# A four-layer graph network: layer 3 in groups of six columns, with partial gather signals, row products on ScalarE and flat scans

### Which function is being tuned?

```python
h = relu(edge_feat @ W1 + b1)                       # 32 -> 64
w_000, w_011, w_101, w_110 = split((h @ W2 + b2).reshape(e, 4, 8, 8))
s_e, v_e = s[src], v[src]                           # 8 scalars, 8 vectors of 3
sh0, sh1 = edge_sh[:, 0], edge_sh[:, 1:4]
m0 = 0.25 * (einsum('ei,eio->eo', s_e * sh0, w_000)
             + 3**-0.5 * einsum('eim,em,eio->eo', v_e, sh1, w_110))
m1 = 0.25 * (einsum('ei,em,eio->eom', s_e, sh1, w_011)
             + einsum('eim,eio->eom', v_e * sh0, w_101))
out = segment_sum(concat(m0, m1), dst) + self_interaction(s, v)
```

### Which lines change?

Only layer 3 changes. A block is eight groups of six columns and one of four; three parts of three groups have a gather signal each. ScalarE multiplies each column's row by its sh0 (`l3_mix`), copies the unscaled scalars beside it, and brings sh1 and the scan mask to PSUM once a block. VectorE makes the dot product per part and frees the rows after the third. Messages and scanned sums lie by feature; the scans run over six features at once, each block's carry is added to its first column, and ScalarE turns the scanned sums back to rows. The rows of `w_mlp2` for the dot product now come ahead of those for the scalars. Index loads wait for `rows_free`.

```diff
-GT = 4
+GT = 6
-SCANS = 3
+NPART = 3
+PG = NG // NPART
+GROUPS = [range(g * GT, min(T, (g + 1) * GT)) for g in range(NG)]
+PARTS = [range(k * PG * GT, min(T, (k + 1) * PG * GT)) for k in range(NPART)]
+SF = 6
+DOT, RAW, VEC, MIX = 0, 5 * MUL, 2 * MUL, 6 * MUL
...
-        l3_msg = [take(T * F, T, F) for _ in range(2)]
+        l3_msg = [take(T * F, F, T) for _ in range(2)]
+        l3_scanned = [take(T * F, F, T) for _ in range(2)]
...
+                free = (L["rows_free"], b + 1) if L is L3 else (L["gathered"][s], turn * (16 * T))
...
+                    done = [PART_GATHERED[k][s] for k in range(NPART) for _ in PARTS[k]]
+                    gather_block(3, L3, l3_rows, l3_idx, i, s, done)
...
+            def mix_part(i, k):
...
+                act.wait_ge(PART_GATHERED[k][s], (i + 1) * (16 * len(cols)))
+                for t in cols:
+                    act.activation(l3_mix[s][:, t, MUL:RAW], l3_rows[s][:, t, :], ACT.Copy, scale=l3_sh[s][:, t, 0:1])
+                act.activation(l3_mix[s][:, cols.start:cols.stop, RAW:MIX], l3_rows[s][:, cols.start:cols.stop, 0:MUL], ACT.Copy)\
+                   .then_inc(L3["mixed"], 1)
+            def bring_near3(i, s, coming=True, ended=True):
+                b = 2 * i + s
+                act.wait_ge(L3["block_done"], b + 2)
+                if coming:
+                    last = act.activation(l3_sh_near, l3_sh[s][:, :, 1:4], ACT.Copy)
+                if ended:
+                    mask = cont[:, bass.ds(b * T - T + 1, T - 1)]
+                    last = act.activation(l3_goes_on[:, :, 1:T], bc(mask, [P, SF, T - 1], 1), ACT.Copy)
+                last.then_inc(L3["near_ready"], 1)
+            def turn_sums3(i, s):
+                act.wait_ge(L3["scanned"], 2 * i + s + 1)
+                act.wait_ge(L3["stored"][s], i * 16)
+                for fs in (slice(0, F // 2), slice(F // 2, F)):
+                    last = act.activation(l3_sums[s][:, :, fs], l3_scanned[s][:, fs, :].rearrange("p f t -> p t f"), ACT.Copy)
+                last.then_inc(L3["sums_ready"], 1)
+            def act_turn(i, first=False, final=False):
+                for k in range(2 * NPART):
+                    s = k // NPART
+                    for n in range(k * PG + 2, k * PG + PG + 2):
+                        if not (final and n >= PER_TURN):
+                            relu(i, n)
+                    if not (final and k == 2 * NPART - 1):
+                        mix_part(i, k + 1)
+                    if k % NPART == 1 and not (first and s == 0):
+                        turn_sums3(i - 1 + s, 1 - s)
+                    if k % NPART == NPART - 1:
+                        bring_near3(i + s, 1 - s, not (final and s == 1))
...
+                    shared = ht % 2
+                    order = ([2, 0, 1], [1, 2, 0]) if shared else (range(ht), range(ht))
...
+                            if shared and half and u == ht - 1:
+                                pe.wait_ge(L3["middle_done"], i * (2 * NG - 2) + n - n // NG + 1)
...
-                    ins = v.tensor_tensor_scan(l3_sums[s][:, :, f], cont[:, bass.ds((2 * i + s) * T, T)], l3_msg[s][:, :, f],
-                                               l3_carry[:, f:f + 1], ALU.mult, ALU.add)
+            def take_carry(i, s):
+                v.wait_ge(L3["stored"][s], i * 16)
+                first = l3_msg[s][:, :, 0]
+                run(v.scalar_tensor_tensor(first, l3_scanned[1 - s][:, :, T - 1], cont[:, bass.ds((2 * i + s) * T, 1)], first,
+                                           ALU.mult, ALU.add))
+            def scan(i, s, f):
+                fs = slice(f, min(f + SF, F))
+                ins = v.tensor_tensor_scan(flat(l3_scanned[s][:, fs, :]), flat(l3_goes_on[:, 0:fs.stop - f, :]),
+                                           flat(l3_msg[s][:, fs, :]), 0.0, ALU.mult, ALU.add)
...
-                v.wait_ge(L3["gathered"][s], i * (16 * T) + 16 * T)
-                v.wait_ge(L3["sh_ready"][s], i + 1)
-                v.tensor_tensor(l3_scal[s][:, :, 0:MUL], rows[:, :, 0:MUL], sh[:, :, 0:1].to_broadcast([P, T, MUL]), ALU.mult)
-                v.tensor_tensor(l3_vec[s], rows[:, :, MUL:F], sh[:, :, 0:1].to_broadcast([P, T, 3 * MUL]), ALU.mult)
+                v.wait_ge(L3["near_ready"], b + 1)
+                if before:
+                    take_carry(*before)
+                for k, part in enumerate(PARTS):
+                    cs = slice(part.start, part.stop)
+                    v.wait_ge(L3["mixed"], b * NPART + k + 1)
+                    ins = v.tensor_tensor(l3_dot[:, cs], rows[:, cs, MUL:F].rearrange("p t (i m) -> p t i m", m=3),
+                                          bc(l3_sh_near[:, cs, :], [P, len(part), MUL, 3], 2), ALU.mult)
+                    if k < NPART - 1:
+                        run(ins)
+                    else:
+                        ins.then_inc(L3["rows_free"], 1)
...
+                    run(v.tensor_reduce(mix[:, cs, DOT:DOT + MUL], l3_dot[:, cs], AX.X, ALU.add))
+                    for g in range(k * PG, k * PG + PG):
...
+                        v.tensor_tensor(p0, w[:, :, 0:2 * MM].rearrange("p t (o i) -> p t o i", i=2 * MUL),
+                                        bc(mix[:, cols, DOT:DOT + 2 * MUL], [P, size, MUL, 2 * MUL], 2), ALU.mult)
...
-                ins.then_inc(L3["rows_free"], 1)
-                v.wait_ge(L3["rows_free"], 2 * i + s + 3)
+                ins.then_inc(L3["block_done"], 1)
```

More of the change, by code:

```diff
@@ L56 @@
 TABLES_STORED = [16, 16 * (1 + LSTEPS), 16 * (1 + 3 * LSTEPS), 16 * (1 + 4 * LSTEPS)]
-assert EP >= N_EDGES + P and C % T == 0 and NB % RING == 0 and C % (2 * KB) == 0 and J % (2 * LT) == 0 and T % GT == 0 and CUTS[-1] == T
+assert EP >= N_EDGES + P and C % T == 0 and NB % RING == 0 and C % (2 * KB) == 0 and J % (2 * LT) == 0 and CUTS[-1] == T
+assert all(len(cols) % 2 == 0 for cols in GROUPS) and NG == NPART * PG
 EDGE_PARTS = {"src": (0, 1), "dst": (1, 2), "edge_weight": (2, 3), "edge_attr4": (3, 7), "edge_attr3": (7, 7 + HF)}
@@ L256, in build @@
         at[0] = 0
-        l3_scal = [take(T * 2 * MUL, T, 2 * MUL) for _ in range(2)]
+        l3_dot = take(T * 3 * MUL, T, MUL, 3)
         assert at[0] <= at_free
@@ L269, in build @@
         l3_p1 = take(4 * GT * MM, 4, GT * MM)
-        l3_vec = [take(T * 3 * MUL, T, 3 * MUL) for _ in range(2)]
-        l3_dot = [take(T * 3 * MUL, T, MUL, 3) for _ in range(2)]
+        l3_mix = [take(T * MIX, T, MIX) for _ in range(2)]
         l3_red = take(4 * T * MUL, 4, T, MUL)
-        l3_msg = [take(T * F, T, F) for _ in range(2)]
+        l3_msg = [take(T * F, F, T) for _ in range(2)]
+        l3_scanned = [take(T * F, F, T) for _ in range(2)]
         l3_sums = [take(T * F, T, F) for _ in range(2)]
-        l3_carry = take(F)
         at[0] = arena_n - 3 * CHUNK * F
@@ L284, in build @@
         l2_norm = [psum[:, 2 + n, 0:2 * T].rearrange("p (t h) -> p t h", h=2) for n in range(2)]
-        l3_sh_near = [bank[1][:, n, 0:4 * T].rearrange("p (t c) -> p t c", c=4) for n in range(2)]
+        l3_hidden = psum[:, 0, 0:HT * P]
+        l3_sh_near = psum[:, 1, 0:3 * T].rearrange("p (t m) -> p t m", m=3)
+        l3_goes_on = psum[:, 1, 3 * T:3 * T + SF * T].rearrange("p (f t) -> p f t", t=T)
+        l3_w = [psum[:, 2 + 3 * n:5 + 3 * n, :].rearrange("p a b -> p (a b)") for n in range(2)]
         near = [bank[n][:, 0, 0:2 * T].rearrange("p (c t) -> p c t", t=T) for n in range(2)]
@@ L314, in build @@
         Z_LOADED = [sem(f"l2_z_loaded{r}") for r in range(ZRING)]
-        L3 = layer_sems(3, "ones_ready carry_ready bias_loaded h_done h_taken", "edge_loaded mlp_loaded sh_ready w_done w_taken")
+        L3 = layer_sems(3, "ones_ready h_done h_taken mixed near_ready block_done scanned middle_done",
+                        "edge_loaded mlp_loaded w_done w_taken")
+        PART_GATHERED = [[sem(f"l3_part{k}_gathered{s}") for s in range(2)] for k in range(NPART - 1)] + [L3["gathered"]]
         LIN = {m: [sem(f"linear_{m}{s}") for s in range(2)] for m in "staged transposed t_ready done taken".split()}
@@ L339, in z_blocks, with load_edges @@
                 both(last, r, r + lead < ZRING)
-        def load_edges(engine, is_unsorted, to, name, part, done, free=None, count=0):
+        def load_edges(engine, is_unsorted, to, name, part, done, *free):
             with engine.If(is_unsorted == 0):
                 rows = part(given[name])
-                if free:
-                    engine.wait_ge(free, count)
+                for semaphore, count in free:
+                    engine.wait_ge(semaphore, count)
                 engine.dma_start(to, rows).then_inc(done, 16)
@@ L400, in load_idx @@
             def load_idx(L, idx, b, s, turn):
+                free = (L["rows_free"], b + 1) if L is L3 else (L["gathered"][s], turn * (16 * T))
                 load_edges(sp, is_unsorted, idx[s], "src", lambda ap: by_edge(ap)[:, bass.ds(b * T, T), 0],
-                           L["idx_loaded"][s], L["gathered"][s], turn * (16 * T))
```

(149 more changed lines are left out.)

18 lines of the change are left out of this document (8 added, 10 removed).

### Where does the old version spend its time?

How to read it: one execution, slowest core, us unless ns; L and a number is a source line. 1 busy time by engine, 2 the same in 40 slices (tenths; PEclk the granted TensorE clock), 3 DMA queues, 4 the chain that set the end, 5 groups by cost and what they waited for, 6 DMA issues and landing times. The chain is left out here.

```text
span 10023.4 us, 49810 instructions
## 1 busy us (share of the span) xinstructions
PE 2036.8 (20%) x9240; PEld 916.1 (9%) x9240; DVE 5307.2 (53%) x10336; ACT 797.3 (8%) x1238; POOL 7263.3 (72%) x7519
## 2 busy tenths in 40 slices
PE   3300000000000000002000000000006777777772
PEld 2200000000000000002000000000004222222221
DVE  9805211112111111112466666667975999999994
ACT  0000000000000000000000000000552111111110
POOL 6777777776777777777777777774776777777774
PEclk9999999999999999996555555555555555555555
DMA  1352111111221121112233333332531112112111
GB/s 33 14 17 50 35 29 25 29 29 36 55 55 55 55 55 52 47 48 60 73 108 108 105 90 108 108 108 60 197 135 29 40 36 42 38 38 42 38 38 25
DMA packets 410122, 586.82 MB, mean 59 GB/s; under 512 B 224135, under 2 KB 344130, under 8 KB 389335
## 3 DMA queue, kind: packets, MB, share of 16 engines
q0 software_dynamic: 232160, 148.47, 10.6%
q1 hardware_dynamic: 118086, 354.04, 10.4%
q10 hardware_dynamic: 59824, 83.85, 3.3%
HBM read 348.70 MB, written 237.17 MB: 58 GB/s over the span
## 5 line engine op out<-in xcount | busy, mean ns | idle before, releaser
L557 POOL DMA_INDIRECT arena<-tab,arena x4992 | 4720.8, 946 | 1517.9 <-issue 1517.6
L557 POOL DMA_INDIRECT arena<-tab_src,arena x1664 | 1619.7, 973 | 502.3 <-issue 502.3
L944 PE MATMUL psum<-w_mlp,arena 64*128 64x256 f32 x3328 | 1019.4, 711 | 0.0
L1233 DVE TENSOR_TENSOR arena<-arena,psum 128x1664 f32<-128x1664 f32 x32 | 60.4, 1888 | 1774.4 <-DMA arena<-tab,arena 1774.4
L1261 DVE TENSOR_TENSOR_SCAN arena<-psum,arena 128x52 f32<-128x52 f32 x2048 | 482.5, 306 | 386.1 <-DMA arena<-fill 374.7
L874 PE MATMUL psum<-arena,from_left 128*128 128x32 f32 x6 | 1.9, 412 | 2681.5 <-DVE arena L993 2232.1
L1164 DVE TENSOR_TENSOR arena<-arena 128x52 f32 x32 | 8.0, 251 | 997.1 <-DMA arena<-tab,arena 994.4
L1461 DVE TENSOR_TENSOR arena<-psum,arena 128x256 f32<-128x256 f32 x1248 | 534.7, 482 | 0.0
L820 ACT ACTIVATE arena<-psum,w_mlp 64x256 f32<-64x256 f32 x832 | 389.9, 469 | 1789.5 <-PE psum L927 1778.8
L1469 DVE TENSOR_REDUCE arena<-arena 128x128 f32<-128x1024 f32 x416 | 501.9, 1207 | 0.0
L557 POOL DMA_INDIRECT fetched<-sums,node_idx_sb x392 | 379.1, 967 | 123.9 <-issue 118.2
(11 more groups left out here) (243 smaller groups left out, 4734.9 us busy)
## 6 DMA issues: line engine op xcount, KB each, us to landing
arena<-tab,arena POOLq DMA_INDIRECT x4992, 2.4
sums<-arena SPq DMA_DIRECT2D x96, 832.0 KB, 3.6
fill<-arena ACTq DMA_DIRECT2D x32, 1664.0 KB, 6.6
arena<-in_edge_attr SPq DMA_DIRECT2D x32, 1664.0 KB, 6.9
arena<-fill SPq DMA_DIRECT2D x32, 1664.0 KB, 7.9
message_logits<-arena SPq DMA_DIRECT2D x32, 1664.0 KB
arena<-message_logits SPq DMA_DIRECT2D x32, 1664.0 KB, 7.6
sums<-arena ACTq DMA_DIRECT2D x32, 884.0 KB, 3.6
```

The source lines that it names most:

```text
L557: pool.indirect_dma_start(out=to, out_offset=None, in_=table, in_offset=bass.IndirectOffsetOnAxis(ap=idx, axis=0)).then_inc(done, 16)
L944: last = pe.matmul(to(half), l3_h[q][on, t * P:(t + 1) * P], w_mlp2[on, :], start=False, stop=True)
```

### How fast was the old version?

| | |
|---|---|
| median of 3 runs | 10025.88 us (10025.45 to 10027.71) |
| profiled execution, its time and its span | 10025.26 us, 10023.4 us |
| busy over the whole span | PE 2036.8, VectorE (DVE) 5307.2, ScalarE 797.3, GpSimd (POOL) 7263.3 us |
| 8000 to 9000 us (layer 3): busy | PE 764.5, VectorE 973.7, ScalarE 180.1, GpSimd 714.9 us |
| granted TensorE clock there | 0.50 |
| first gather of layer 3; first product of a block; end of the last scan | 7605.0; 7671.6; about 9882 us |

### What did the forecast say?

Gathers and VectorE were taken to bound layer 3, ending the scans at 9734 or 9776 us instead of 9882. That saves 106 to 148 us; 121 was taken, giving 9905 us, range 9868 to 9965.

### Did it help?

The edit saved 1.4% of the run time.

The changed kernel took 9887.3 us (median of four, 9884.7 to 9894.6) against 10025.9 us: 138.6 us less, ratio 0.9863 (95% interval 0.9846 to 0.988). The profiled execution took 9887.44 us with a span of 9885.6 us.

A forecast was written before the change was run, and what follows sets the result against it.

The forecast's parts named there:

- The gathers are a floor near 65.4 us a block: Layer 3, GpSimd: a block cannot fall below about 65.4 us, 69.1 less 3.7 of waiting, whatever VectorE saves.
- VectorE comes out at 65 us a block: Layer 3, VectorE: savings less new costs bring a block from 68.8 to an estimated 65 us, level with the gathers.
- the sh0 products: Layer 3, VectorE: losing the two products by sh0 saves about 2 us a block.
- the scans at 2.5: Layer 3, VectorE: six flat scans for 32 short ones, valued at 2.5 us saved, since short scans overlap.
- nine groups for thirteen: Layer 3, VectorE: fewer groups in a block spare fixed costs, some 2 us.
- three smaller dot products, the carry and the wait for ScalarE's copy: Layer 3, VectorE: new costs of about 2 us, the wait being for ScalarE's single mask and sh copy.
- the long stride: Layer 3, VectorE: messages written at a stride of 52 elements may cost another 1 us.
- Rows come free a third of a block earlier, so GpSimd's wait should go: Layer 3, GpSimd: rows freed after the last dot product should remove its wait for VectorE, 3.7 us a block.
- The end: last third, tail, scan and transposition add about 36 us to the gathers: End of layer 3: by gathers alone, blocks end near 9698 us, and about 36 more gives 9734.
- VectorE's own reckoning gives 9776: Layer 3's end counted on VectorE: 7671 + 32 x 65.5 + 9 = 9776 us.
- Slower, if ScalarE holds relus behind gather waits: Layer 3, in-order ScalarE delays relus, handoffs cost each group 1 us: 74 us a block, about 10180 us; slower 0.08.

### Why was the prediction right on the time and wrong on one cause?

The main cause: VectorE's work on a block of layer 3 fell from 68.8 to 64.5 us, below the 65.7 us that GpSimd needs to issue the block's 52 gathers. VectorE stopped holding the gathers back, and 31 blocks at 65.70 instead of 68.83 us gave 97 us. The other 42 us are the end: with a signal for each third, VectorE works through the last block while its gathers still run. That needs the faster VectorE too. At 64.5 us a block it caught up with the gathers: it opened the second block 66.0 us after that block's gathers began, and the last block only 29.3 us after. With 32 short scans in place of six flat ones it took 66.28 us a block and did not catch up; the gathers kept 65.78 us a block, and from the last block's first gather to the stored sums it took 160.4 us instead of 105.8. The change was forecast at 9905 us (9868 to 9965) and took 9887.3.

- *The gathers are a floor near 65.4 us a block.* Right: 65.70. The forecast took 3.7 us of waiting from 69.1 us, the mean of the blocks that waited; the first two blocks of the kernel before, which did not wait, took 65.3. With a VectorE product left out, 4.2 us a block, the kernel took 9881.16 us, only 6 us less.
- *VectorE comes out at 65 us a block.* Right in kind, 0.5 us too high: 64.5. (The terms add up to 65.3, and the sum used 65.5.) Of the terms, the sh0 products were put at 2 us (with them back on VectorE a block took 66.36 us, 1.9 more), the scans at 2.5, and nine groups for thirteen at 2. In the traces a scan's share of a group shrank as forecast: four columns took 4.6 to 4.7 us with three scans and 4.1 without, six columns about 6.4 with one flat scan and 5.9 without, so some 5.8 us a block became 3.1. The groups with their scans fell from 59.8 to 54.1 us a block, 5.7 us where the two terms were 4.5: the term for fewer groups was too small, about 3 us by this difference. Against that stood, as forecast, about 2 us for three smaller dot products, the carry and the wait for ScalarE's copy, and 1.2 us for the long stride. But the flat form alone accounts for only part: with 32 short scans, mask in PSUM and carry beforehand, a block took 66.28 us, 1.8 more, 0.5 of which was a wait at the block's start.
- *Rows come free a third of a block earlier, so GpSimd's wait should go.* GpSimd's wait for VectorE went (106.6 us in all before, none after), but this step failed: with the rows freed at the block's end as before, the kernel took 9888.75 us and the gathers 65.74 us a block. GpSimd had waited because VectorE was the slower of the two, 68.8 us a block against 65.4 for the gathers alone, and was busy almost throughout; an earlier release does not shorten its work. A faster VectorE was the cause, not the earlier release.
- *The end: last third, tail, scan and transposition add about 36 us to the gathers; VectorE's own reckoning gives 9776.* The scans ended at 9740.4 us, near the 9734 that the gathers with these 36 us were to give. The 36 us came out: 32.3 from the last gather to the end of the scans, and the sums were read 7.9 us after that where the kernel before took 4.2. The gathers ended at 9708, 10 us later than forecast. VectorE's own sum was 36 us too high, 32 of them because a block took 64.5 us and not 65.5. The forecast lay between its two sums, nearer to VectorE's, and so came out 18 us too high. With one signal for the whole block, the kernel took 9928.84 us with the loop unchanged.
- *Slower, if ScalarE holds relus behind gather waits.* It did not come. Between 7700 and 9600 us VectorE of the changed kernel never waited for TensorE's weights; its only wait for ScalarE was 0.9 us a block for the mask copy. With the product back on VectorE and 52 ScalarE products a block fewer, the kernel was 53 us slower, not faster. Waits of VectorE in that stretch (total us, times, longest):

```profile
DVE arena L1512 <- ACT psum L850: 25.7, 29, 1.0
```

What stays open is how the rest of VectorE's saving divides: groups of six were not undone alone, so their 3 us are an estimate from the traces, and the place of the mask and that of the carry were not separated.

The changed kernel stands on two floors 1.3 us apart. Lighter VectorE alone gave 6 us, which is within the noise, three gathers fewer alone nothing; by this a further gain would need both, which no run tried.

### What carries over to other kernels?

When two engines pass buffers to each other, write down each one's own time a block before pricing a change: the gain from the slower one ends at the other's time, and a wait for buffers can be the mark of a slower partner, as here, and not of a late release. Splitting a signal paid here at the end of the stage, by about the time that it let the last block overlap (42 us), and once, and only because the engine behind it had caught up; in a loop that runs at the other engine's pace it paid nothing. Moving the product by sh0 to ScalarE, which before the change was busy for 180 of 1000 us in this layer and works in order, was worth about its full price, 53 us for 1.9 us a block; no run shows when its waits would begin to cost.

### What did the hardware show that was not expected?

Some gathers of the changed kernel last longer. Of 1,501 GpSimd instructions between 7740 and 9600 us, 53 gathers took 1.05 us or more instead of 0.94, together 19 us, and every one of them overlapped the three adds at the block's end (L1572), VectorE instructions with both inputs in SBUF; of the 75 gathers that overlapped these adds, 22 were not stretched so. No gather away from these adds took over 0.98 us, though most ran beside VectorE instructions with one input in PSUM. Timeline of the changed kernel:

```profile
8507.36 0.95 POOL L576 DMA_INDIRECT arena<-tab,arena  x1 [0.30 <-issue]
8508.08 2.56 DVE L1572 TENSOR_TENSOR arena<-arena 128x416 f32<-128x416 f32 x3
8508.61 1.15 POOL L576 DMA_INDIRECT arena<-tab,arena  x1 [0.30 <-issue]
8510.07 1.32 POOL L576 DMA_INDIRECT arena<-tab,arena  x1 [0.30 <-issue]
8511.70 0.97 POOL L576 DMA_INDIRECT arena<-tab,arena  x1 [0.30 <-issue]
```

Before the change GpSimd sat waiting during those adds, and only two gathers of 1,400 took 1.05 us or more. Both ran beside the short scans, which then had both inputs in SBUF and took 0.3 us each; the 376 gathers beside such scans took 1.06 us at most. In the run with a product left out there were about 30 stretched gathers and 12 us, 7 us less, about what that run won; that this is the cause is not shown. The Trainium skill's page "SBUF — State Buffer", section "Who interferes with whom", says that a VectorE instruction with two SBUF inputs contends with a GpSimd instruction that reads SBUF; the trace agrees beside the adds, where 0.94 us became 1.15 and 1.32, while beside the short scans hardly anything shows.

Long strides cost: the tail's products with a 624-byte output stride took 0.91 us instead of 0.67 us for the same 416 elements with 12 bytes (L1568 against L1474). The Trainium skill's page "SBUF — State Buffer", section "Door 1: The DMA port swizzle", says in its note on cachelines that accesses crossing to a new 16-byte line pay a penalty; the trace agrees in direction, with 12-byte strides the cheaper.
